# Values products of two successive units issued together in a causal attention with a mixture of experts

## The chip, the cores and the metric

The kernel runs on one NeuronCore of a Trainium2 chip. The metric is the device time of one execution in microseconds: 252.87 is the median of three runs (252.57 to 253.41). The engines are TensorE (PE; its weight loads are listed as PEld), VectorE (DVE), ScalarE (ACT), GpSimd (POOL) and SyncE (SP, which issues most DMAs).

## What is computed

The input x is 1024 tokens of 256 channels. The result is x + attention(LN(x)) + mixture(LN(x)). The attention is causal, with 16 heads of 16 channels:

```
fused = einsum('btc,fc->btf', x, W_attn)        # queries, keys, values and 8 low channels of each head
Qf = concat([ws * Q_std, where(use_ra, wr * K_low, ws * Q_low)])
Kf = concat([ws * K_std, where(use_ra, wr * Q_low, ws * K_low)])
scores = einsum('bhqd,bhkd->bhqk', Qf, Kf) / sqrt(D), masked above the diagonal
out = einsum('bhqk,bhkd->bhqd', softmax(scores), V)
return einsum('btc,oc->bto', out, W_proj)
```

The mixture has 8 experts of width 128, of which each token takes the two best of a router.

## The kernel before

The mixture of experts comes first, to about 125 us. Then come 48 units of attention, which the change touches: 4 groups g of 4 heads, and in each group 12 units i. I call unit i of a group "unit i"; over all groups it is n = 12 g + i. A unit is one block of 128 keys (kt) against a half hf of the queries (512 columns, or those from the diagonal on). Its columns are 512, 128, 256, 384 for units 0 to 3 (first half of the queries) and 512, 128, 256, 384, 512, 512, 512, 512 for units 4 to 11 (second half). HALF_ENDS holds units 3 and 11, the last of each half. Units 0 to 3 and 5 to 8 lie on the diagonal.

All engines run a list written out by hand, in order, with semaphores. For each unit:

- TensorE, `scores` (L1119): products of keys and queries into four banks STB in turn, one entry for each head of 384 or 512 columns (4 entries), or one for two heads (2 entries) where the unit has 128 or 256. Entry s waits until the exponential of entry s - 4 is done (p_done).
- ScalarE (L642): the exponential of each entry into `prob`, three buffers in turn.
- GpSimd, `keep_causal` (L504): two selects on a unit on the diagonal.
- TensorE, `values` (L1136): for each of the 4 heads `prob` times the values, with 32 columns of weights each, so that the four heads take a quarter of the array each and run beside one another. All units of a half add up in one bank, PVB. Each product of float32 operands shows as two in the trace, a first and a second round of four heads.

The exponentials need the maximum of each row, which is found a group ahead: `row_scores` (L1047) computes the scores once more in the other orientation, in three banks in turn, and VectorE takes their maxima (L839 plain, L844 with the mask; a "row" below is one such product and its maximum). The table `slot_maxima` spreads the rows of a group over units 9 to 11 of the group two before it and units 0 to 8 of the one before. Behind unit 8 VectorE joins the parts (L852), TensorE turns them (`turn_max`, L1055, in unit 9, behind its second scores), and VectorE splits the negated maxima in two (L862, L864), which SP copies into the query stack (L363). I call L1055 "the turn". `row_scores` waits for a bank that VectorE has read.

When a half is done: ScalarE copies PVB to `oraw` (`evacuate`, L627), VectorE transposes it and takes reciprocals (`normalise`, L910, L913), GpSimd weighs and splits it (`weigh_output`, L512 to L518), VectorE transposes it back (`turn_back`, L952), and GpSimd places it (`place_output`, L527). `values` of the first unit of the next half waits for the copy (o_out). In the last group there are no rows any more. There `project` (L1155) multiplies finished halves with the projection weights, in pieces (b, group) that the table PIECES assigns to units; the last pieces wait for the last halves (last_done). Behind the last unit come sums, the last normalisation and the last pieces.

In this version TensorE issues, in unit n, the scores and rows of unit n, the pieces of projection, and then the values of unit n - 1.

Of the kernel before, what the change touches and what calls it, by code (L numbers as in the profile page):

```python
# [31 lines left out]
G = H // GH  # L32
# [68 lines left out]
def entries_before(n):  # L101
# [3 lines left out]

PIECES = [[(0, 0), (0, 1)], [(0, 2)], [(1, 0)], [(1, 1)], [(1, 2), (2, 0)], [(2, 1)], [(2, 2)],
          [(0, 3), (1, 3)], [(3, 0)], [(3, 1)], [(3, 2)], []]


def half_of(n):  # L110

    return n // NATT * (T // HALF) + ATTU[n % NATT][0]
# [70 lines left out]
def block_kernel(nc, x, small, w_qk, w_vr, w_pj, w_exp, out):  # L183
    with ExitStack() as ctx:
# [227 lines left out]
        def _(pool):  # L412
# [116 lines left out]
            for n in range(G * NATT):  # L529
                if on_diagonal(n):  # L530
                    keep_causal(n)
                if n >= 3 and (n - 3) % NATT in HALF_ENDS and half_of(n - 3) < 2 * G - 2:
                    weigh_output(half_of(n - 3))
                if n >= 5 and (n - 5) % NATT in HALF_ENDS and half_of(n - 5) < 2 * G - 2:
                    place_output(half_of(n - 5))

# [11 lines left out]
        def _(act):  # L548
# [72 lines left out]
            def evacuate(n):  # L621

                m = half_of(n)
                act.wait_ge(pv_mm, n + 1)
                if m >= 2:
                    act.wait_ge(o_turn, m - 1)
                nc.scalar.activation(oraw[m % 2][:, :], PVB[:, :], ACT.Copy).then_inc(o_out, 1)  # L627
# [6 lines left out]
            for g in range(G):  # L634
                for i, (hf, kt, q0, w, wc) in enumerate(ATTU):
# [3 lines left out]
                    for e, heads in enumerate(ENTRY_HEADS[i]):  # L639
# [4 lines left out]
                                             ACT.Exp, scale=SCORE_SCALE).then_inc(p_done, 1)  # L644
                    if n > 0 and (n - 1) % NATT in HALF_ENDS:
                        evacuate(n - 1)
            act.wait_ge(proj_mm, 4)
# [5 lines left out]
        def _(dve):  # L653
# [306 lines left out]
            for g in range(G):  # L960
                for i in range(NATT):
                    maxima = slot_maxima(g, i)
                    n = g * NATT + i
                    if i and turns(g, i - 1):
                        split_max(g + 1)
                    if n >= 2 and (n - 2) % NATT in HALF_ENDS:
                        normalise(half_of(n - 2), maxima)
                    else:
                        for gi in maxima:
                            row_max(*gi)  # L970
                    if n >= 4 and (n - 4) % NATT in HALF_ENDS and half_of(n - 4) < 2 * G - 2:
                        turn_back(half_of(n - 4))
                    if turns(g, i):
# [14 lines left out]
        def _(pe):  # L988
# [173 lines left out]
            for g in range(G):  # L1162
                pe.wait_ge(row_in[g], 16 * ROW_DMAS)
                for i in range(NATT):
# [10 lines left out]
                    if g == G - 1:  # L1175
                        for b, of in PIECES[i]:
                            project(b, [of])
                    if g or i:
                        values(*divmod(g * NATT + i - 1, NATT))
            values(G - 1, NATT - 1)  # L1180
            pe.wait_ge(mix_added, 4)
# [48 lines left out]
```

## Time and profile before

| | |
|---|---|
| median of the runs | 252.87 us |
| the profiled execution | 253.34 us, span of the core 251.6 us |
| mean granted TensorE clock | 0.993 of full |
| busy: PE / PEld / DVE / ACT / POOL | 234.9 / 157.3 / 174.4 / 118.0 / 122.9 us |
| attention, from the first scores to the last values | 125.0 to 243.1 us |
| the turns of the maxima | 146.00, 177.31, 208.60 us |

The span is what the rows below count in, from 0. Products of TensorE are pipelined: a row's duration overlaps the next row's start, so distances between starts are what counts.

### The profile page before, as it was taken

What the parts mean: (1) busy time and instruction counts of PE and PEld (TensorE: products, weight loads), DVE (VectorE), ACT (ScalarE), POOL (GpSimd) and SP (SyncE); (2) the same over time, 40 slices, a digit from 0 to 9 for tenths busy, and PEclk for the clock granted to TensorE, in tenths of its full rate; (3) what the DMA queues carried; (4) which work ended last, traced back from release to release, by engine and by line L of the source; (5) the groups of instructions that cost most, each with busy time, mean ns of one, the idle gap of its engine ahead of it and who ended that gap; (6) DMA issues with size and microseconds to landing.
All of it is one profiled execution on the core that took longest, in us unless ns stands there. A gap on an engine that the chain in (4) does not pass through costs nothing.

```text
span 251.6 us, 4021 instructions
## 1 busy us (share of the span) xinstructions
PE 234.9 (93%) x1355; PEld 157.3 (62%) x1355; DVE 174.4 (69%) x514; ACT 118.0 (47%) x240; POOL 122.9 (49%) x173
## 2 busy tenths in 40 slices
PE   7769999989899999999889999999999999999993
PEld 2349876778787878788755555545555453576542
DVE  2995664477777696887679998899988996117023
ACT  2137953311202123100267757567575677785840
POOL 8268981866786985844432510456104461263100
PEclk9979999999999999999999999999999999999999
DMA  6913049959760499510000002960000000000202
GB/s 192 413 35 160 0 69 225 282 117 146 125 172 4 83 149 140 131 47 0 3 1 0 3 5 26 142 91 1 7 3 0 0 0 9 0 0 14 73 3 85
DMA packets 6990, 18.59 MB, mean 74 GB/s; under 512 B 1708, under 2 KB 2220, under 8 KB 6068
## 3 DMA queue, kind: packets, MB, share of 16 engines
q1 hardware_dynamic: 6376, 17.60, 31.4%
q10 hardware_dynamic: 592, 0.71, 0.8%
q8 instruction: 11, 0.18, 0.3%
q14 instruction: 11, 0.09, 0.1%
HBM read 10.77 MB, written 1.08 MB: 47 GB/s over the span
## 4 chain that ended last, share of the span: by engine, by line
PE 48%; DVE 22%; POOL 11%; issue 7%; ACT 6%; DMA 5%; SPq 0%; DVEq 0%; ACTq 0%; POOLq 0%
PE banks L1136 12%; PE banks L1119 10%; PE banks L1047 8%; PE banks L1069 7%; DVE banks L844 5%; DVE mx L839 4%; POOL act_t L482 4%; PE banks L1081 4%; ACT prob L642 3%; PE banks L1155 3%; PE banks L1029 3%; DMA xs<-in_x 2%; DMA cwb<-cw_scratch 2%; POOL gate_up_lo L465 2%; ACT act_t L620 1%
## 5 line engine op out<-in xcount | busy, mean ns | idle before, releaser
L642 ACT ACTIVATE prob<-banks 128x512 f32<-128x512 f32 (+2 forms) x160 | 76.8, 559 | 31.1 <-PE banks L1119 30.8
L1047 PE MATMUL banks<-k_stack,q_stack 128*128 128x512 f32 (+3 forms) x192 | 62.5, 358 | 3.2 <-DVE mx L844 1.6
L844 DVE CUSTOM_DVE_ANT_0 banks<-banks,mask_w 128x128 f32<-128x128 f32 (+3 forms) x128 | 59.4, 511 | 2.0 <-PE banks L1047 1.5
L504 POOL TENSOR_SCALAR_AFFINE_SELECT prob<-prob 128x256 f32<-128x256 f32 x64 | 25.4, 408 | 71.4 <-ACT prob L642 70.8
L1119 PE MATMUL banks<-q_stack,k_stack 128*128 128x512 f32 (+2 forms) x160 | 58.4, 404 | 0.0
L1119 PEld LDWEIGHTS banks<-q_stack,k_stack 128*128 128x128 f32 x160 | 28.6, 188 | 31.2 <-ACT prob L642 22.5
L839 DVE TENSOR_REDUCE mx<-banks 128x1 f32<-128x512 f32 x64 | 41.4, 683 | 5.0 <-PE banks L1047 4.9
L1047 PEld LDWEIGHTS banks<-k_stack,q_stack 128*128 128x128 f32 x192 | 34.7, 188 | 14.0 <-DVE mx L844 6.7
L1136 PE MATMUL banks<-prob,v_aug 128*32 128x512 f32 (+3 forms) x384 | 40.9, 497 | 1.5 <-ACT prob L642 1.1
L620 ACT ACTIVATE act_t<-banks 128x512 f32<-128x512 f32 x16 | 9.6, 599 | 48.5 <-PE banks L1069 48.5
L487 POOL TENSOR_TENSOR act_lo<-act_t,act_hi 128x512 fp32r<-128x512 f32 x15 | 19.3, 1289 | 21.6 <-DVE act_hi L827 21.6
L1069 PE MATMUL banks<-xnT_hi,gate_up_hi 128*128 128x512 f32 x64 | 25.6, 399 | 0.7 <-DVE act_t L820 0.4
L1069 PE MATMUL banks<-xnT_lo,gate_up_hi 128*128 128x512 f32 x64 | 25.1, 392 | 0.0
L1069 PE MATMUL banks<-xnT_hi,gate_up_lo 128*128 128x512 f32 x64 | 25.1, 391 | 0.0
L482 POOL TENSOR_TENSOR act_t<-act_t,cwb 128x512 f32<-128x512 f32 x16 | 20.6, 1289 | 7.8 <-DMA cwb<-cw_scratch 7.8
L813 DVE SCALAR_TENSOR_TENSOR act_t<-act_t,banks 128x512 f32<-128x512 f32 x16 | 11.0, 689 | 18.3 <-ACT act_t L620 18.3
L1081 PE MATMUL banks<-down_hi,act_hi 128*128 128x256 f32 x64 | 18.3, 285 | 0.7 <-POOL act_lo L487 0.5
L1081 PE MATMUL banks<-down_hi,act_lo 128*128 128x256 f32 x64 | 18.1, 283 | 0.0
L1081 PE MATMUL banks<-down_lo,act_hi 128*128 128x256 f32 x64 | 18.1, 283 | 0.0
L844 DVE DVE_READ_ACCUMULATOR2_ANT mx<- 128x1 f32 x128 | 17.8, 139 | 0.0
L1136 PEld LDWEIGHTS banks<-prob,v_aug 128*32 128x32 f32 x384 | 7.7, 107 | 14.0 <-ACT prob L642 7.2
L1069 PEld LDWEIGHTS banks<-xnT_hi,gate_up_hi 128*128 128x128 f32 x64 | 12.1, 188 | 3.7 <-issue 1.1
(156 smaller groups left out, 335.2 us busy)
## 6 DMA issues: line engine op xcount, KB each, us to landing
cwb<-cw_scratch SPq DMA_DIRECT2D x16, 256.0 KB, 4.8
eraw<-in_w_exp SPq DMA_DIRECT2D x4, 768.0 KB, 7.3
q_stack<-qT_hi SPq DMA_DIRECT2D x16, 128.0 KB, 4.9
k_stack<-kT_hi SPq DMA_DIRECT2D x16, 128.0 KB, 5.0
xs<-in_x SPq DMA_DIRECT2D x1, 1024.0 KB, 4.8
q_stack<-qT_lo SPq DMA_DIRECT2D x8, 128.0 KB, 4.9
k_stack<-kT_lo SPq DMA_DIRECT2D x8, 128.0 KB, 6.5
xs<-in_x SPq DMA_DIRECT2D x3, 256.0 KB, 5.1
```

Of the source, the lines that this page charges most:

```text
L482: pool.tensor_tensor(act_t[f % 3][:, :], act_t[f % 3][:, :], cwb[f % 3][:, :], ALU.mult).then_inc(act_w, 1)
L487: pool.tensor_tensor(act_s[f % 2][1][:, :], act_t[f % 3][:, :], act_s[f % 2][0][:, :], ALU.subtract).then_inc(act_lo, 1)
L504: pool.affine_select(out=part, in_=part, compare_op=ALU.is_ge, fill=0.0, base=0, pattern=[[0, 2], [1, P]], channel_multiplier=-1).then_inc ...
L620: nc.scalar.activation(act_t[f % 3][:, :], GATEB[:, :], ACT.Tanh, scale=0.5).then_inc(th_done, 1)
L642: nc.scalar.activation(prob[n % 3][:, heads[0]:heads[-1] + 1, 0:w], STB[s % 4][:, 0:len(heads) * w].rearrange("p (h q) -> p h q", h=len(he ...
L839: ins = nc.vector.tensor_reduce(mx[g % 2][:, piece, slot(heads[0]), qt:qt + 1], max_bank(g, i)[:, 0:w], AX, ALU.max)
L844: ins = nc.vector.tensor_tensor_reduce(src, src, mask_w[:, HALF - w:HALF], 1.0, MASKED, ALU.add, ALU.max, mx[g % 2][:, piece, slot(hh), qt ...
L1047: ins = nc.tensor.matmul(max_bank(g, i)[:, j * wc:(j + 1) * wc], qst[g % 3][:, slot(hh), qt * P:(qt + 1) * P], kst[g % 3][:, hh // 2, k0:k ...
L1069: ins = nc.tensor.matmul(b[:, :], egu[e % 2][a][:, at + c * P:at + (c + 1) * P], xnT[z][:, c, hf * HALF:(hf + 1) * HALF], start=(c == 0 an ...
L1081: ins = nc.tensor.matmul(MIXB[tt // 2][:, (tt % 2) * C:(tt % 2 + 1) * C], act_s[f % 2][a][:, t * P:(t + 1) * P], edn[e % 3][z][:, :], star ...
L1119: nc.tensor.matmul(STB[s % 4][:, 0:len(heads) * w].rearrange("p (h q) -> p h q", h=len(heads)), kst[g % 3][:, heads[0] // 2, kt * P:(kt + ...
L1136: ins = nc.tensor.matmul(PVB[hh * PAD:(hh + 1) * PAD, q0 - hf * HALF:HALF], vaug[:, kt, g * GH + hh, :], prob[n % 3][:, hh, 0:w], start=(k ...
```

## The change

The table of projection pieces moves those of units 6 to 10 one unit later, so that unit 6 has none and unit 11 has the last one. Each step of an output (copy, normalisation, weighing, turning back, placing) is issued one unit later. TensorE issues no values in odd units, and in even units n those of units n - 2 and n - 1 behind one another.

```diff
--- before.py
+++ after.py
@@ -103,8 +103,8 @@
     return n // NATT * sum(map(len, ENTRY_HEADS)) + sum(map(len, ENTRY_HEADS[:n % NATT]))
 
 
-PIECES = [[(0, 0), (0, 1)], [(0, 2)], [(1, 0)], [(1, 1)], [(1, 2), (2, 0)], [(2, 1)], [(2, 2)],
-          [(0, 3), (1, 3)], [(3, 0)], [(3, 1)], [(3, 2)], []]
+PIECES = [[(0, 0), (0, 1)], [(0, 2)], [(1, 0)], [(1, 1)], [(1, 2), (2, 0)], [(2, 1)], [],
+          [(2, 2)], [(0, 3), (1, 3)], [(3, 0)], [(3, 1)], [(3, 2)]]
 
 
 def half_of(n):
@@ -529,10 +529,10 @@
             for n in range(G * NATT):
                 if on_diagonal(n):
                     keep_causal(n)
-                if n >= 3 and (n - 3) % NATT in HALF_ENDS and half_of(n - 3) < 2 * G - 2:
-                    weigh_output(half_of(n - 3))
-                if n >= 5 and (n - 5) % NATT in HALF_ENDS and half_of(n - 5) < 2 * G - 2:
-                    place_output(half_of(n - 5))
+                if n >= 4 and (n - 4) % NATT in HALF_ENDS and half_of(n - 4) < 2 * G - 2:
+                    weigh_output(half_of(n - 4))
+                if n >= 6 and (n - 6) % NATT in HALF_ENDS and half_of(n - 6) < 2 * G - 2:
+                    place_output(half_of(n - 6))
 
 
         def prep_views(u, b):
@@ -642,8 +642,8 @@
                         nc.scalar.activation(prob[n % 3][:, heads[0]:heads[-1] + 1, 0:w],
                                              STB[s % 4][:, 0:len(heads) * w].rearrange("p (h q) -> p h q", h=len(heads)),
                                              ACT.Exp, scale=SCORE_SCALE).then_inc(p_done, 1)
-                    if n > 0 and (n - 1) % NATT in HALF_ENDS:
-                        evacuate(n - 1)
+                    if n > 1 and (n - 2) % NATT in HALF_ENDS:
+                        evacuate(n - 2)
             act.wait_ge(proj_mm, 4)
             nc.scalar.activation(xs[:, 6, :], out_tile(6), ACT.Copy).then_inc(out_six, 1)
             act.wait_ge(out_six, 1)
@@ -963,13 +963,13 @@
                     n = g * NATT + i
                     if i and turns(g, i - 1):
                         split_max(g + 1)
-                    if n >= 2 and (n - 2) % NATT in HALF_ENDS:
-                        normalise(half_of(n - 2), maxima)
+                    if n >= 3 and (n - 3) % NATT in HALF_ENDS:
+                        normalise(half_of(n - 3), maxima)
                     else:
                         for gi in maxima:
                             row_max(*gi)
-                    if n >= 4 and (n - 4) % NATT in HALF_ENDS and half_of(n - 4) < 2 * G - 2:
-                        turn_back(half_of(n - 4))
+                    if n >= 5 and (n - 5) % NATT in HALF_ENDS and half_of(n - 5) < 2 * G - 2:
+                        turn_back(half_of(n - 5))
                     if turns(g, i):
                         join_max(g + 1)
                     if g == G - 2 and i >= NATT - 2:
@@ -1175,9 +1175,12 @@
                     if g == G - 1:
                         for b, of in PIECES[i]:
                             project(b, [of])
-                    if g or i:
-                        values(*divmod(g * NATT + i - 1, NATT))
-            values(G - 1, NATT - 1)
+                    n = g * NATT + i
+                    if n and n % 2 == 0:
+                        values(*divmod(n - 2, NATT))
+                        values(*divmod(n - 1, NATT))
+            for i in (NATT - 2, NATT - 1):
+                values(G - 1, i)
             pe.wait_ge(mix_added, 4)
             for tt in range(4, TT):
                 nc.tensor.matmul(out_tile(tt), identf[:, :], xs[:, tt, :], start=False, stop=False, skip_group_check=True)
```

On TensorE, in units 10 and 11 of group 0 (q_stack0), with the rows of group 2 (q_stack2), the first rows here being behind the values or rows of unit 9. Before:

```order
L1136 MATMUL banks2<-prob2,v_aug 32x512 x4
L1119 MATMUL banks1<-q_stack0,k_stack0 128x512
L1047 MATMUL banks3<-k_stack2,q_stack2 128x384
...
L1119 MATMUL banks3<-q_stack0,k_stack0 128x512
L1047 MATMUL banks3<-k_stack2,q_stack2 128x512
L1136 MATMUL banks2<-prob0,v_aug 32x512 x4
L1119 MATMUL banks1<-q_stack0,k_stack0 128x512
```

The same place with the change:

```order
L1047 MATMUL banks0<-k_stack2,q_stack2 128x384
L1119 MATMUL banks1<-q_stack0,k_stack0 128x512
L1047 MATMUL banks3<-k_stack2,q_stack2 128x384
...
L1119 MATMUL banks3<-q_stack0,k_stack0 128x512
L1047 MATMUL banks3<-k_stack2,q_stack2 128x512
L1136 MATMUL banks2<-prob2,v_aug 32x512 x4
L1136 MATMUL banks2<-prob0,v_aug 32x512 x4
L1119 MATMUL banks1<-q_stack0,k_stack0 128x512
```

The values of unit 8 (prob2) have moved behind the scores and rows of unit 10, directly ahead of those of unit 9 (prob0). Between units 8 and 10 eight scores and nine rows now stand without values between them.

On VectorE, in units 7 and 8 of a middle group, ahead of the joining of the maxima (L852). Before:

```order
L839 TENSOR_REDUCE mx0<-banks3 128x1
L952 STREAM_TRANSPOSE onrm0<-ohl 128x512
L844 ISA banks0,mx0<-banks0,mask_w 128x512
...
L844 ISA banks0,mx0<-banks0,mask_w 128x512
L844 ISA mx0 128x1
L852 TENSOR_TENSOR mx0<-mx0 128x4x4
```

With the change:

```order
L839 TENSOR_REDUCE mx0<-banks3 128x1
L844 ISA banks0,mx0<-banks0,mask_w 128x512
...
L844 ISA banks0,mx0<-banks0,mask_w 128x512
L844 ISA mx0 128x1
L952 STREAM_TRANSPOSE onrm0<-ohl 128x512
L852 TENSOR_TENSOR mx0<-mx0 128x4x4
```

The transpose of an output (onrm) stands behind the four masked rows of unit 8 instead of ahead of them.

On TensorE, in units 10 and 11 of the last group. Before:

```order
L1119 MATMUL banks3<-q_stack0,k_stack0 128x512
L1155 MATMUL banks0<-projT_hi,qT_hi 128x256
...
L1155 MATMUL banks0<-projT_lo,qT_hi 128x256
L1136 MATMUL banks2<-prob0,v_aug 32x512 x4
L1119 MATMUL banks1<-q_stack0,k_stack0 128x512 x2
...
L1119 MATMUL banks3<-q_stack0,k_stack0 128x512
L1136 MATMUL banks2<-prob1,v_aug 32x512 x4
L1136 MATMUL banks2<-prob2,v_aug 32x512 x4
```

With the change:

```order
L1136 MATMUL banks2<-prob2,v_aug 32x512 x4
L1136 MATMUL banks2<-prob0,v_aug 32x512 x4
L1119 MATMUL banks1<-q_stack0,k_stack0 128x512 x2
...
L1119 MATMUL banks3<-q_stack0,k_stack0 128x512
L1155 MATMUL banks0<-projT_hi,qT_hi 128x256
...
L1155 MATMUL banks0<-projT_lo,qT_hi 128x256
L1136 MATMUL banks2<-prob1,v_aug 32x512 x4
L1136 MATMUL banks2<-prob2,v_aug 32x512 x4
```

The last piece of projection (projT with qT) stands behind the last scores instead of ahead of the values of unit 9. The last two blocks of values were behind one another before as well.

## Rows read from the trace of the kernel before

**Rows 1.** The page: busy time, and the weight loads of the values (busy, mean ns, idle).

```profile
PE 234.9 (93%) x1355; PEld 157.3 (62%) x1355; DVE 174.4 (69%) x514; ACT 118.0 (47%) x240; POOL 122.9 (49%) x173
L1136 PEld LDWEIGHTS banks<-prob,v_aug 128*32 128x32 f32 x384 | 7.7, 107 | 14.0 <-ACT prob L642 7.2
```

**Rows 2.** Stretches: us, busy by PE, PEld, DVE, ACT, POOL; clock; DMA share, GB/s.

```profile
125.00:146.00 21.00, 20.13 (x128) 11.23 (x126) 18.11 (x51) 14.72 (x32) 8.59 (x20) 1.00 0.00 1
146.00:177.31 31.31, 30.66 (x185) 16.52 (x186) 28.03 (x89) 20.29 (x43) 10.88 (x24) 1.00 0.37 53
```

**Rows 3.** Chain of waits behind the last turn: start, us, what.

```profile
211.47 0.99 PE banks L1136 x8
212.47 1.12 PE banks L1119 x4
```

**Rows 4.** Order of time, PE: start, us, engine, line; in brackets the idle time before.

```profile
152.23 0.50 PE L1119 MATMUL banks<-q_stack,k_stack 128*128 128x512 f32 x1
152.57 0.40 PE L1047 MATMUL banks<-k_stack,q_stack 128*128 128x512 f32 x1
...
166.66 0.45 PE L1047 MATMUL banks<-k_stack,q_stack 128*128 128x384 f32 x1 [0.21 <-DVE mx L839]
167.03 0.85 PE L1136 MATMUL banks<-prob,v_aug 128*32 128x384 f32 x8
```

**Rows 5.** Order of time, PE, windows inside one block of values.

```profile
235.83 1.06 PE L1136 MATMUL banks<-prob,v_aug 128*32 128x512 f32 x8
236.28 0.61 PE L1136 MATMUL banks<-prob,v_aug 128*32 128x512 f32 x4
```

**Rows 6.** Order of time, DVE, group 1.

```profile
151.06 0.60 DVE L844 CUSTOM_DVE_ANT_0 banks<-banks,mask_w 128x384 f32<-128x384 f32 x1
151.58 0.73 DVE L844 CUSTOM_DVE_ANT_0 banks<-banks,mask_w 128x512 f32<-128x512 f32 x1
...
153.01 0.70 DVE L844 CUSTOM_DVE_ANT_0 banks<-banks,mask_w 128x512 f32<-128x512 f32 x1 [0.65 <-PE banks L1047]
...
156.08 1.89 DVE L839 TENSOR_REDUCE mx<-banks 128x1 f32<-128x512 f32 x3 [0.47 <-PE banks L1047]
...
159.62 0.71 DVE L910 STREAM_TRANSPOSE oturn<-oraw 128x512 f32<-128x512 f32 x1 [0.65 <-ACT oraw L627]
```

**Rows 7.** Order of time, group 0, DVE and PE.

```profile
128.19 0.33 DVE L844 CUSTOM_DVE_ANT_0 banks<-banks,mask_w 128x128 f32<-128x128 f32 x1
...
128.44 0.69 DVE L839 TENSOR_REDUCE mx<-banks 128x1 f32<-128x512 f32 x1
...
128.83 1.06 PE L1136 MATMUL banks<-prob,v_aug 128*32 128x512 f32 x8 [0.59 <-ACT prob L642]
...
130.60 0.69 DVE L839 TENSOR_REDUCE mx<-banks 128x1 f32<-128x512 f32 x1 [1.48 <-PE banks L1047]
```

**Rows 8.** Order of time, ACT: copy of a half, and exponentials of units.

```profile
158.92 0.60 ACT L627 ACTIVATE oraw<-banks 128x512 f32<-128x512 f32 x1 [0.96 <-PE banks L1136]
159.42 0.65 ACT L642 ACTIVATE prob<-banks 128x256 f32<-128x256 f32 x2
...
221.51 1.64 ACT L642 ACTIVATE prob<-banks 128x384 f32<-128x384 f32 x4 [0.34 <-PE banks L1119]
...
240.02 2.06 ACT L642 ACTIVATE prob<-banks 128x512 f32<-128x512 f32 x4 [0.53 <-PE banks L1119]
```

**Rows 9.** Order of time, PE, last group.

```profile
217.59 0.50 PE L1119 MATMUL banks<-q_stack,k_stack 128*128 128x256 f32 x2
...
239.42 1.20 PE L1119 MATMUL banks<-q_stack,k_stack 128*128 128x512 f32 x4
...
242.13 1.07 PE L1136 MATMUL banks<-prob,v_aug 128*32 128x512 f32 x8 [0.52 <-ACT prob L642]
```

**Rows 10.** The copies of negated maxima: order of time on SP, and DMA issues.

```profile
209.54 2.75 SPq L363 DMA_DIRECT2D q_stack<-negm  x4
...
q_stack<-negm SPq DMA_DIRECT2D x4, 8.0 KB, 2.0
```

## The prediction

> **What bounds the kernel now.** I read the busy line of the page first, then the stretches of the attention, then the chain of waits, then the rows around single values products. TensorE is busy 93% of the span [rows 1], but that is a mean: in one full group of heads, 31.3 us long, VectorE is busy 28.03 us, ScalarE 20.29 and GpSimd 10.88, all at the full granted clock [rows 2]. So in groups 0 to 2 there are two near bounds. VectorE has 31.31 - 28.03 = 3.28 us of waiting in a group, and TensorE alternates between running on (VectorE then waits for its rows [rows 6]) and waiting for VectorE to free one of the three banks of row scores (the row product at 166.66 [rows 4]). After the last turn of maxima at 208.60 there are no row scores left; TensorE runs on, one unit in 0.99 + 1.12 us [rows 3], and ScalarE's four exponentials of a unit take 2.06 us [rows 8]: nearly the same.
>
> **What a switch to values and back costs.** Four scores and one block of values take 2.12 us in steady state (211.47 to 213.59 is 0.99 + 1.12 and a rounding) [rows 3]. The scores are 0.23 each: the 1.12 is 0.43 for the first and three of 0.23. The block's length grows by 0.21 per 128 columns (1.06 at 512 columns, 0.85 at 384 [rows 4, 5]), so 512 columns stream in 0.85. 2.12 - 0.92 - 0.85 = 0.35 us is fixed: 0.15 inside the block, 0.11 on the first score behind it (0.34 to the next product at 152.57 instead of 0.23 [rows 4]), 0.09 ahead of it. A second block behind the first should pay none of it: inside a block the second round of four heads, on the same columns of the array and with weights of its own, starts 0.45 after the first (235.83, 236.28 [rows 5]), which is its streaming; the weight loads of 0.107 each [rows 1] don't show. Two 512-column units then take 0.15 + 1.70 = 1.85. No two blocks stand back to back in this trace without a wait (the last two are parted by 0.52 for ScalarE [rows 9]), so the saving of a pair lies between nothing and 0.35; I take 0.35, as the round inside a block is the nearest row.
>
> The Trainium skill, "TensorE: Matmul & The Clock Gate", Part 3, The mechanism, speaks against this: a weight load overlaps products in flight only where it goes to other rows of the array, and here all use all 128 rows. By that rule each of the two rounds of the second block would also pay its weight load, and the saving would shrink to 0.35 - 0.21. The 0.45 of the second round speaks against the rule here; what it would do to the time is rival (4).
>
> The change merges 23 of 24 pairs (the last two blocks were adjacent), so 23 x 0.35 = 8.05 us of TensorE's time go. If TensorE alone set the pace, that would be 244.8. It doesn't; so stage by stage.
>
> **Group 0 (to the turn at 146.0).** Here the block of unit 0 waits 0.59 for ScalarE, and behind it VectorE waits 1.48 for the rows of unit 2 [rows 7]. Afterwards the scores and rows of unit 2 stand ahead of that block, and the 1.48 goes. In its place come a wait behind the pair 0+1 (VectorE is done with the row at 128.44 at 130.60 - 1.48 = 129.12, the third row of unit 2 is placed at 129.18, values at 129.60, 1.21 of values for 512 and 128 columns, 0.28 for a first score of 384 and 0.44 to VectorE's next row at 131.54, against the end of three rows of 0.60 at 130.92: 0.6), the like of it behind 2+3 (0.55), 0.1 for the evacuation, and the 0.68 at the start stays. That is 1.93 against 21.00 - 18.11 = 2.89 [rows 2]: **-1.0 us**.
>
> **Groups 1 and 2 (two periods of 31.3).** VectorE's work is the same, only later: the two transposes of an output each move one unit, and the second now stands between the rows of unit 8 and the joining of the maxima; so the period is 28.03 plus its waits. TensorE can be three rows ahead. Behind the pair 8+9: a bank is seen free 0.06 after its row (the last values start 0.05 behind the end of the exponentials, 242.13 against 240.02 + 2.06 [rows 8, 9]); from such a late row to the values 0.42 (0.37 at 384 columns [rows 4], which is 0.10 more than a product in stride would take, and 0.05 for 512); pair 1.85; first score to row 0.34; row to VectorE 0.44 (152.57 to 153.01 [rows 4, 6]): 3.11. VectorE covers with two rows of 384 columns at 0.52 (151.06 to 151.58) and one masked of 512 at 0.65: 1.69. **Wait 1.4**, was 0.65 [rows 6]. Behind 10+11: 0.06 + 0.37 + 1.85 + 0.22 (a first score of half the columns) + 0.44 = 2.94, cover one row of 0.60 (three in 1.89 [rows 6]) and two of 0.50 (two heads of 0.25 each, 128.19 to 128.44 [rows 7]): **1.3**; before, 0.47 ahead of these rows and 0.65 for the output copy behind them [rows 6]. Then the output copy: it now stands behind the exponentials of unit 1, so 0.45 from the score to ScalarE (as the 0.44 to VectorE), 0.65 of exponentials, and 0.70 from the copy's start to VectorE's transpose (158.92, 159.62 [rows 6, 8]); VectorE has only one row of 0.60 meanwhile: **0.55**. The pairs 2+3, 4+5 and 6+7 are small (1.21 each); there three rows and a transpose cover about 2.3 to 2.5 us, and the way round costs as much: nothing. The turn itself stays at 0.4. Sum 3.65 against 3.28: **+0.35 a group, +0.7 for both**. TensorE's 2.1 us saved per group end up as its own waits for banks. If the second block saved nothing, the two pairs ahead of VectorE's waits would cost 0.35 more each, 2.1 us over the three groups, and the seven pairs of the last stretch 2.45: 4.6 us more, the far bound.
>
> **After the turn at 208.60 (call it 0).** TensorE and ScalarE now alternate more coarsely: after a pair the first unit's exponentials start 0.60 behind its first score (239.42, 240.02 [rows 8, 9]), and the second unit's scores can't be ahead of them by more than four entries. Step by step, with 2.06 for four exponentials, 1.64 at 384 columns, 0.65 for two of 256 and 0.50 to 0.60 for a copy [rows 8], 0.06 from a release to a product, and the 0.10 for a product that starts after a wait: the fourth score of unit 10 waits for the fourth exponential of unit 9 (1.63) to 1.69; pair 8+9 from 2.11; scores of unit 11 at 3.97; exponentials 4.57 to 6.63; the fourth score of unit 0 at 6.69, eight projections 0.94, pair 10+11 at 8.06, scores of unit 1 at 9.92. Before, 217.59 - 208.60 = 8.99 [rows 9]: 0.93 behind. The small units win it back: pair 0+1 from 11.75, unit 3 at 12.96; pair 2+3 from 16.53, unit 5 at 17.74; there the values of unit 4 wait about 0.4 for the copy of the half (evacuation 18.85 to 19.45), unit 7 at 20.72; unit 8 waits 0.45 for exponentials; pair 6+7 from 24.29, unit 9 at 25.50; unit 10 waits 0.7; pair 8+9 from 29.12; scores of unit 11 at 30.97 against 239.42 - 208.60 = 30.82 [rows 9]. The last piece of projection is now behind these scores and is covered by their 2.06 us of exponentials (0.47 plus 1.0 of values); without that cover it would cost 0.47. From there to the end nothing differs. **+0.15 us**, where six savings of 0.35 and the 0.47 are eaten by ScalarE's starts. Without the 0.10 per late product it would be -0.26.
>
> **Costed at nothing.** GpSimd's share of an output and its placing move one unit; it is busy 10.88 of 31.3 [rows 2]. The piece (2,2) that needs the last placed half is moved one unit too. The four small transfers of negated maxima go out from 0.94 after the turn for 2.75 us and land 2.0 after each [rows 10], by 5.1 or a little later; the next group's first scores stand 8.7 us after the turn in a middle group, and at 5.1 in the last one, where a landing 0.3 later hides behind the exponentials those scores wait for.
>
> **Sum.** -1.0 + 0.7 + 0.15 = -0.15 us: 253.34 of the profiled execution (251.6 span and 1.74 around it) becomes 253.2, and the median of the runs, 0.47 lower than that one, 252.87 becomes **252.7**. Each of the waits is good to 0.2 or 0.3 and there are about fifteen; for this case I give 251.5 to 253.9. What a measurement of this kernel can tell from no change is about 0.3%, 0.76 us.
>
> **Rivals.** (1) VectorE is not starved, since TensorE's saved time lets it run three rows ahead at each pair: then groups 1 and 2 shrink by 2.1 each, and -1.0 - 4.2 + 0.15 gives 247.8. For it: VectorE's 3.28 us of waits are all on TensorE or ScalarE. Against: 1.69 of cover for 3.11. (2) The tail keeps its savings, because exponentials and scores fit as now: seven pairs and the piece, 7 x 0.35 + 0.47 = 2.9 off, 249.7. For it: ScalarE still waits 0.34 and 0.53 in the two units shown [rows 8]; against: 2.06 of exponentials beside 2.12 of TensorE's unit leave no room for a start that comes 0.6 late once in two units. (3) The copy of an output half decides. There is one bank for values; units 0 and 4 can't start before the copy, which has one unit more of exponentials ahead of it. In the middle groups my walk has it ready just 0.1 ahead of both. If it is late by 0.4, 0.3 is lost at each of the seven places: 2.1 us, 254.8. It decides from about 0.2 late. For it: the 0.65 wait for the copy at 159.62 [rows 6]; against: rows are placed in front of those blocks, which delay TensorE as well. (4) The second block pays its weight loads, 0.107 for each of two rounds [rows 1]: 0.21 at two pairs of each of three groups and at seven in the tail, 13 x 0.21 = 2.7, 255.4. The second round's start [rows 5] is against it.
>
> **Chances.** Forecast 0.66 (of it 0.18 faster by over 0.3%, 0.43 within, 0.05 slower, since the 0.10 of a late product is taken at every wait), rival 1 0.08, rival 2 0.07, rival 3 0.11, rival 4 0.08. Faster 0.33, within 0.43, slower 0.24. The range reaches from rival 2 to rival 3, 249.7 to 254.8, and leaves out rivals 1 and 4.
>
> **What would show it.** The pair in one block of about 1.85 us and 0.34 to the next product; VectorE's 1.48 at 130.6 gone and the turn of group 0 near 145.0; periods between turns near 31.7, with waits of 1.3 to 1.4 of VectorE behind the pairs 8+9 and 10+11; from the last turn to the last scores near 31.0, with ScalarE idle 0.6 to 0.9 behind each pair. I am wrong if VectorE's waits in a middle group fall below 3 us, if the pair takes over 2.0, or if the copy of an output is what ends TensorE's wait at units 0 and 4.

## The result and the profile after

| | before | after |
|---|---|---|
| median, 18 runs of each | 252.70 us (252.19 to 254.39) | 252.06 us (251.19 to 252.72) |
| ratio | | 0.9959, 95% interval 0.9942 to 0.9976 |
| span of the profiled execution | 251.6 us | 249.8 us |
| first score to first turn (group 0) | 20.99 | 19.82 |
| turn to turn (groups 1 and 2) | 31.31, 31.29 | 31.20, 31.20 |
| last turn to the end of the last values | 34.53 | 34.90 |
| first score to the end of the last values | 118.12 | 117.12 |

By the ratio the change gains 0.41%, about 1.04 us (0.6 to 1.5 by the interval); the two medians lie 0.64 apart. The attention of the two profiles differs by 1.00, inside that interval. Their spans differ by 1.8, of which 0.84 lies ahead of the first score (125.01 and 124.17), in code that the change doesn't touch; that part varies from execution to execution (it is at 125.38 in e9 below), so each stage is measured from its own first instruction here.

The page's busy line, which answers to [rows 1]; then the stretches by group, as [rows 2] (us, busy by PE, PEld, DVE, ACT, POOL, clock, DMA):

```profile
PE 234.0 (94%) x1355; PEld 156.9 (63%) x1355; DVE 174.0 (70%) x514; ACT 116.9 (47%) x240; POOL 122.8 (49%) x173
```

```profile
124.17:143.99 19.82, 19.56 (x128) 11.52 (x126) 17.80 (x51) 14.44 (x32) 8.00 (x20) 1.00 0.00 0
143.99:175.19 31.20, 30.65 (x185) 16.49 (x185) 27.54 (x89) 20.53 (x43) 10.89 (x25) 1.00 0.38 54
```

TensorE's busy time in a middle group is as before (30.65 against 30.66), though half of the switches to values are gone: a product's row (0.40 below) is longer than the distance to the next (0.24), so short waits for a bank hide in the busy time. What did change is VectorE: 27.54 us of work in place of 28.03.

TensorE around the first pair of 512-column units, as [rows 4] (start, us, engine, line):

```profile
148.95 1.92 PE L1136 MATMUL banks<-prob,v_aug 128*32 128x512 f32 x16
150.80 0.50 PE L1119 MATMUL banks<-q_stack,k_stack 128*128 128x512 f32 x1
151.14 0.40 PE L1047 MATMUL banks<-k_stack,q_stack 128*128 128x512 f32 x1
151.38 0.39 PE L1119 MATMUL banks<-q_stack,k_stack 128*128 128x512 f32 x1
```

Sixteen products from 148.95 to 150.80, 1.85 us, and 0.34 to the next product. The second block pays no switch.

VectorE's waits in group 0, as [rows 7], and then all those in group 1 that are over 0.1 us, as [rows 6] (in brackets the idle time and who ended it):

```profile
130.69 0.43 DVE L844 CUSTOM_DVE_ANT_0 banks<-banks,mask_w 128x256 f32<-128x256 f32 x1 [0.62 <-PE banks L1047]
135.71 0.57 DVE L844 CUSTOM_DVE_ANT_0 banks<-banks,mask_w 128x384 f32<-128x384 f32 x1 [0.51 <-PE banks L1047]
138.81 1.89 DVE L839 TENSOR_REDUCE mx<-banks 128x1 f32<-128x512 f32 x3 [0.16 <-PE banks L1047]
...
144.31 0.28 DVE L862 TENSOR_SCALAR negm<-banks 32x128 fp32r<-32x128 f32 x1 [0.38 <-PE banks L1055]
151.58 0.70 DVE L844 CUSTOM_DVE_ANT_0 banks<-banks,mask_w 128x512 f32<-128x512 f32 x1 [1.44 <-PE banks L1047]
158.30 0.69 DVE L839 TENSOR_REDUCE mx<-banks 128x1 f32<-128x512 f32 x1 [1.32 <-PE banks L1047]
159.40 0.71 DVE L910 STREAM_TRANSPOSE oturn<-oraw 128x512 f32<-128x512 f32 x1 [0.40 <-ACT oraw L627]
```

In group 0 the wait of 1.48 has become 0.62. In group 1 there were seven such waits, 3.09 us in all; now there are four, 3.54 us in all, and the two long ones stand where the pairs 8+9 and 10+11 hold TensorE.

The end of VectorE's work for the next group's maxima, at the second turn of each kernel (175.19 and 177.31). Before, with the transpose (L952) ahead of the masked rows:

```profile
176.26 0.73 DVE L844 CUSTOM_DVE_ANT_0 banks<-banks,mask_w 128x512 f32<-128x512 f32 x1
176.91 0.14 DVE L844 DVE_READ_ACCUMULATOR2_ANT mx<- 128x1 f32 x1
177.08 0.17 DVE L852 TENSOR_TENSOR mx<-mx 128x16 f32<-128x16 f32 x1
```

After, with the transpose between them and the joining (L852):

```profile
173.72 0.74 DVE L844 CUSTOM_DVE_ANT_0 banks<-banks,mask_w 128x512 f32<-128x512 f32 x1
174.37 0.15 DVE L844 DVE_READ_ACCUMULATOR2_ANT mx<- 128x1 f32 x1
174.37 0.71 DVE L952 STREAM_TRANSPOSE onrm<-ohl 128x512 f32<-128x512 f32 x1
175.00 0.14 DVE L852 TENSOR_TENSOR mx<-mx 128x16 f32<-128x16 f32 x1
```

From the start of the last masked row to the joining it was 0.82, which is 0.17 more than the 0.65 from one masked row to the next: the read-out of the maximum (0.14) stands alone there, and 0.03 passes before the joining. After the change the read-out (174.37) runs beside the transpose.

TensorE in the last group, as [rows 9], from the turn at 206.39:

```profile
208.62 1.92 PE L1136 MATMUL banks<-prob,v_aug 128*32 128x512 f32 x16
210.47 1.20 PE L1119 MATMUL banks<-q_stack,k_stack 128*128 128x512 f32 x4
211.91 1.77 PE L1119 MATMUL banks<-q_stack,k_stack 128*128 128x512 f32 x4 [0.25 <-DMA q_stack<-negm]
...
216.43 0.50 PE L1119 MATMUL banks<-q_stack,k_stack 128*128 128x256 f32 x2
...
226.08 1.28 PE L1136 MATMUL banks<-prob,v_aug 128*32 128x512 f32 x16 [0.33 <-ACT oraw L627]
...
237.58 1.20 PE L1119 MATMUL banks<-q_stack,k_stack 128*128 128x512 f32 x4
```

The scores of unit 1 stand 10.04 behind the turn (216.43 - 206.39), where they stood 8.99 [rows 9]: 1.05 lost by then. From there to the end it takes 24.86 instead of 25.54: 0.68 won back. ScalarE in the same stretch, as [rows 8]:

```profile
206.07 4.03 ACT L642 ACTIVATE prob<-banks 128x512 f32<-128x512 f32 x8 [1.42 <-PE banks L1119]
211.06 4.03 ACT L642 ACTIVATE prob<-banks 128x512 f32<-128x512 f32 x8 [0.97 <-PE banks L1119]
```

It runs through the exponentials of two units and then waits for scores that stand behind a pair, 1.0 to 1.4 in these rows and 0.92 to 1.82 over the whole stretch.

### The profile page after: what moved, and what is told of

Same layout as the page of the kernel before. It is cut to its first block, busy times and chain, and to the rows that moved or that the text cites. A ratio compares the mean times of both kernels' runs of the same rounds, so it can differ in the third digit from the quotient of the medians.

```text
span 249.8 us, 4021 instructions
## 1 busy us (share of the span) xinstructions
PE 234.0 (94%) x1355; PEld 156.9 (63%) x1355; DVE 174.0 (70%) x514; ACT 116.9 (47%) x240; POOL 122.8 (49%) x173
## 4 chain that ended last, share of the span: by engine, by line
PE 42%; DVE 23%; DMA 10%; POOL 10%; issue 7%; SPq 4%; ACT 3%; DVEq 0%; POOLq 0%; ACTq 0%
PE banks L1136 11%; PE banks L1119 10%; PE banks L1047 9%; DVE banks L844 6%; DMA cwb<-cw_scratch 5%; DVE mx L839 4%; POOL act_t L482 4%; PE banks L1069 3%; PE banks L1155 3%; PE banks L1029 2%; DMA xs<-in_x 2%; PE banks L1081 2%; POOL act_lo L487 2%; SPq L340 2%; POOL gate_up_lo L465 2%
## 5 line engine op out<-in xcount | busy, mean ns | idle before, releaser
L1047 PE MATMUL banks<-k_stack,q_stack 128*128 128x512 f32 (+3 forms) x192 | 66.1, 376 | 3.5 <-DVE mx L844 1.9
L1119 PE MATMUL banks<-q_stack,k_stack 128*128 128x512 f32 (+2 forms) x160 | 57.2, 399 | 0.2 <-DMA q_stack<-negm 0.2
L1047 PEld LDWEIGHTS banks<-k_stack,q_stack 128*128 128x128 f32 x192 | 34.2, 188 | 23.8 <-DVE mx L844 12.9
L839 DVE TENSOR_REDUCE mx<-banks 128x1 f32<-128x512 f32 x64 | 40.9, 680 | 4.1 <-PE banks L1047 3.9
L1136 PE MATMUL banks<-prob,v_aug 128*32 128x512 f32 (+3 forms) x384 | 36.1, 492 | 0.4 <-ACT oraw L627 0.3
L1136 PEld LDWEIGHTS banks<-prob,v_aug 128*32 128x32 f32 x384 | 10.2, 109 | 16.4 <-issue 7.2
```

The lines of the kernel that those rows point to most:

```text
L839: ins = nc.vector.tensor_reduce(mx[g % 2][:, piece, slot(heads[0]), qt:qt + 1], max_bank(g, i)[:, 0:w], AX, ALU.max)
L1047: ins = nc.tensor.matmul(max_bank(g, i)[:, j * wc:(j + 1) * wc], qst[g % 3][:, slot(hh), qt * P:(qt + 1) * P], kst[g % 3][:, hh // 2, k0:k ...
L1119: nc.tensor.matmul(STB[s % 4][:, 0:len(heads) * w].rearrange("p (h q) -> p h q", h=len(heads)), kst[g % 3][:, heads[0] // 2, kt * P:(kt + ...
L1136: ins = nc.tensor.matmul(PVB[hh * PAD:(hh + 1) * PAD, q0 - hf * HALF:HALF], vaug[:, kt, g * GH + hh, :], prob[n % 3][:, hh, 0:w], start=(k ...
```

## The experiments

The expectations speak of **theory A**, formed on reading the two traces: the change gains where one wait goes, the 1.48 us of group 0, and in VectorE's slightly shorter work; the rest of what TensorE saves comes back as waits, for the three banks of rows in the middle groups and for ScalarE in the last. Against it stand the rivals that each expectation names, above all that the pairs pay everywhere. Each profile's stages are counted as in the table above, and each ratio is to the kernel before on the same chip.

**e1: the kernel before with only unit 0's values moved behind unit 2.**

```diff
-                    if g or i:
-                        values(*divmod(g * NATT + i - 1, NATT))
+                    n = g * NATT + i
+                    if n == 2:
+                        values(0, 0)
+                    if n > 1:
+                        values(*divmod(n - 1, NATT))
```

> The kernel before, with one edit: the values of unit 0 of group 0 are issued behind the scores and rows of unit 2, directly ahead of those of unit 1; all else as before, outputs too. Theory A (the gain is the wait of 1.48 us of VectorE at the start of group 0, which goes): from the first score to the first turn 20.99 becomes 19.9 to 20.3, the later periods stay at 31.3, the time falls by 0.7 to 1.1 us (ratio 0.9955 to 0.997). Theory B (the gain is the sum of TensorE's saved switches over all pairs): one of 23 pairs, at most 0.35 us, ratio 0.9985 to 1.000.

Ratio 0.9969 (0.9952 to 0.9986). VectorE's wait and the stretches of groups 0 and 1:

```profile
131.34 0.43 DVE L844 CUSTOM_DVE_ANT_0 banks<-banks,mask_w 128x256 f32<-128x256 f32 x1 [0.62 <-PE banks L1047]
```

```profile
124.82:145.09 20.27, 19.99 (x127) 11.35 (x125) 18.18 (x51) 14.63 (x32) 8.51 (x20) 1.00 0.01 1
145.09:176.39 31.30, 30.65 (x186) 16.55 (x186) 28.02 (x89) 20.28 (x43) 10.85 (x24) 1.00 0.37 53
```

One merged pair of 24 brings 0.72 in group 0 and 0.78 of the 1.00 over the attention; everything behind it stays as it was. Theory A holds here.

**e2: after, with the joining of the maxima issued ahead of `turn_back`.** This asks whether the transpose now in front of the joining costs its 0.65.

```diff
-                    if n >= 5 and (n - 5) % NATT in HALF_ENDS and half_of(n - 5) < 2 * G - 2:
-                        turn_back(half_of(n - 5))
                     if turns(g, i):
                         join_max(g + 1)
+                    if n >= 5 and (n - 5) % NATT in HALF_ENDS and half_of(n - 5) < 2 * G - 2:
+                        turn_back(half_of(n - 5))
```

> The changed kernel, with the joining of the maxima issued ahead of the transpose of an output behind unit 8, instead of behind it. Theory A (VectorE's work and waits set the period of groups 1 and 2): the turn comes 0.4 us sooner, the transpose fills the 0.38 us in which VectorE waits for the turn, less 0.15 to 0.2 for a drain that is no longer hidden; periods 31.20 become 30.8 to 31.0, time 0.5 to 1.0 us below the changed kernel, ratio to before 0.992 to 0.994. Theory B (TensorE sets it): TensorE's list is unchanged, 0 to 0.1 us, ratio as of the changed kernel, 0.996.

Ratio 0.9943 (0.9915 to 0.9970); periods 30.91 and 30.92, the end from the last turn 35.27.

```profile
144.90:175.81 30.91, 30.53 (x186) 16.51 (x186) 27.61 (x90) 20.43 (x42) 10.90 (x24) 1.00 0.38 55
```

The 0.38 behind the turn is gone, since the transpose fills it. A period falls by 0.29, less than the 0.38. Group 0 ends 0.35 sooner (19.47), but in the last group the earlier turn finds ScalarE not yet done, so 0.37 comes back there (the pair 8+9 starts 2.58 behind the turn instead of 2.23). Over the attention that is 0.55 less than after. So the place of the turn alone moves about 0.35 between the first stage and the last; the periods of groups 1 and 2 don't depend on it.

**e3: after, with the copy of a half on ScalarE one unit earlier again.**

```diff
-                    if n > 1 and (n - 2) % NATT in HALF_ENDS:
-                        evacuate(n - 2)
+                    if n > 0 and (n - 1) % NATT in HALF_ENDS:
+                        evacuate(n - 1)
```

> The changed kernel, with the copy of a finished half issued on ScalarE ahead of the exponentials of units 1 and 5, instead of behind them (as in the kernel before). Theory A (VectorE's waits set the period): the wait of 0.40 us for the copy in groups 1 and 2 and TensorE's 0.33 us in the last group go; periods 30.8 to 31.0, the last stretch 0.2 to 0.4 shorter, in all 0.6 to 1.2 us below the changed kernel. Rival: the exponentials of units 1 and 5 come 0.5 us later and the values of units 0 and 1 wait for them instead: no change within 0.3 us.

Ratio 0.9896 (0.9865 to 0.9927). The period:

```profile
144.10:174.76 30.66, 30.10 (x185) 16.45 (x185) 27.33 (x89) 20.33 (x43) 10.86 (x25) 1.00 0.39 55
```

VectorE's 0.40 for the copy goes, a period falls by 0.54 (0.33 of it idle time, 0.21 work), and the end by 0.39 (34.51), where TensorE's 0.33 at unit 4 is gone. 1.52 us less over the attention than after, more than expected: delaying the copy cost the change more than its whole gain of 1.00.

**e4: after, with four banks for rows and three for scores up to unit 9 of group 2**, where the rows end; behind that, four for scores again. It tests whether the banks hold the pairs back. Two lines of the edit; the waits of TensorE and ScalarE follow the new banks:

```diff
-(7, 0, 1)[(n - IN_MIXTURE) % 3]
+(7, 0, 1, 6)[(n - IN_MIXTURE) % 4]
...
+(2, 3, 4)[s % 3] if s < FOUR_FROM else (6, 2, 3, 4)[...]
```

> The changed kernel, with four banks for row scores and three for scores up to unit 10 of group 2, from there four for scores. Theory A (the waits of 1.44 and 1.32 us behind the pairs 8+9 and 10+11 are VectorE running out of three rows): one more row of 0.5 to 0.6 us covers, both waits fall to 0.7 to 0.9, periods 31.20 become 30.0 to 30.4, time 1.5 to 3 us below the changed kernel. Rival: three score banks hold TensorE back by as much: periods 31.0 to 31.5, no gain.

Ratio 0.9831 (0.9799 to 0.9864).

```profile
150.53 0.70 DVE L858 CUSTOM_DVE_ANT_0 banks<-banks,mask_w 128x512 f32<-128x512 f32 x1 [0.91 <-PE banks L1061]
156.66 0.69 DVE L853 TENSOR_REDUCE mx<-banks 128x1 f32<-128x512 f32 x1 [0.73 <-PE banks L1061]
```

```profile
143.46:173.15 29.69, 28.74 (x185) 16.70 (x185) 27.24 (x89) 20.28 (x44) 10.90 (x25) 1.00 0.40 56
```

The two long waits fall from 1.44 and 1.32 to 0.91 and 0.73, by about one row each, and a period by 1.5, more than expected: VectorE's work fell too, from 27.54 to 27.24. The banks were what held the pairs back.

**e8: the kernel before with the same four banks, without pairs.** The same edit as in e4.

> The kernel before, values one at a time, with four banks for row scores and three for scores up to unit 9 of group 2. Theory A (without pairs TensorE is ahead of VectorE's rows only now and then; its own switches are then the bound, so the fourth bank helps little without the pairs): periods 30.6 to 31.2, 0.3 to 1.5 us below the kernel before. Rival (the fourth bank gives the gain by itself, the pairs have no part in it): periods 29.7 to 30.2, 3 us or more below the kernel before, ratio 0.988 or less.

Ratio 0.9889 (0.9863 to 0.9915).

```profile
145.09:175.15 30.06, 29.41 (x186) 16.28 (x186) 27.78 (x89) 20.29 (x43) 10.84 (x24) 1.00 0.39 56
```

A miss for theory A: the period is in the range of its rival, the ratio just short of the rival's 0.988. The fourth bank is worth 1.25 a period without pairs and 1.5 with them, so it is mostly a gain of its own. On top of it the change brings 1.57 over the attention (115.66 to 114.09), without it 1.00.

**e5: after, with the values of the last group one at a time and its copies earlier.** Theory A located the loss of the last group in its pairs.

```diff
-                    if n > 1 and (n - 2) % NATT in HALF_ENDS:
-                        evacuate(n - 2)
+                    late = 1 if n >= (G - 1) * NATT else 2
+                    if n >= late and (n - late) % NATT in HALF_ENDS:
+                        evacuate(n - late)
...
-                    if n and n % 2 == 0:
+                    if n > (G - 1) * NATT:
+                        values(*divmod(n - 1, NATT))
+                    elif n and n % 2 == 0:
...
-            for i in (NATT - 2, NATT - 1):
-                values(G - 1, i)
+            values(G - 1, NATT - 1)
```

> The changed kernel, with the values of the last group (from unit 1 on) issued one unit at a time behind the scores of the next unit, and its two copies a unit earlier, as in the kernel before; pairs stay in the other groups. Theory A (in the last stretch the pairs make ScalarE start late, which eats their saved switches): the stretch from the last turn to the end falls from 43.4 to 42.8 to 43.1, time 0.3 to 0.6 us below the changed kernel, ratio about 0.994. Theory B (saved switches are the gain everywhere): it rises by five or six of 0.35, 1.5 to 2 us, ratio 1.002 to 1.004.

A miss: ratio 0.9976 (0.9955 to 0.9997), and the end from the last turn is 35.02, no better than 34.90. TensorE's early rows here (the lines are one further down):

```profile
206.73 0.28 PE L1056 MATMUL banks<-identf,mx 128*32 128x128 f32 x1 [0.20 <-DVE mx L853]
...
208.95 1.93 PE L1137 MATMUL banks<-prob,v_aug 128*32 128x512 f32 x16
...
216.76 0.50 PE L1120 MATMUL banks<-q_stack,k_stack 128*128 128x256 f32 x2
```

Unit 1 stands 10.03 behind the turn, as after (10.04). The 1.05 is lost before the last group's own values: at the pairs 8+9 and 10+11 of group 2, which run behind the turn. From unit 1 on, the pairs take 24.86 and the single blocks 24.99. But this run also has the early copies, and with those the pairs take 24.48 (e3, 34.51 - 10.03): at equal copies the pairs of the last group gain 0.51. That made **theory C**: only the two pairs of group 2 lose.

**e9: after, with the values of units 8 to 11 of group 2 single.** TAIL is 3.

```diff
-                    if n and n % 2 == 0:
+                    if (G - 1) * NATT - TAIL <= n <= (G - 1) * NATT:
+                        values(*divmod(n - 1, NATT))
+                    elif n and n % 2 == 0:
```

> The changed kernel, with the values of units 8 to 11 of group 2 issued one unit at a time behind the scores of the next unit; pairs everywhere else. Theory C (the last stretch lost its 0.4 us at the pairs 8+9 and 10+11 of group 2, units of 512 columns without rows between them, where ScalarE starts late; the pairs of the last group cost nothing): scores of unit 1 of the last group stand 9.0 us behind the last turn instead of 10.0, the stretch from the last turn to the end of the values is 33.8 to 34.1 instead of 34.9, time 0.8 to 1.1 us below the changed kernel, ratio 0.992. Rival (the loss lies in the whole of the last stretch, wherever ScalarE alternates with pairs): the pairs of the last group lose it again, 34.6 to 34.9, 0 to 0.3 us.

Ratio 0.9930 (0.9903 to 0.9957).

```profile
207.62 0.28 PE L1055 MATMUL banks<-identf,mx 128*32 128x128 f32 x1 [0.20 <-DVE mx L852]
...
208.30 1.06 PE L1136 MATMUL banks<-prob,v_aug 128*32 128x512 f32 x8
209.90 6.33 ACT L642 ACTIVATE prob<-banks 128x512 f32<-128x512 f32 x12 [0.54 <-PE banks L1119]
...
216.63 0.50 PE L1119 MATMUL banks<-q_stack,k_stack 128*128 128x256 f32 x2
```

Unit 1 is at 9.01, and the end at 33.89: 1.01 less than after, with everything ahead of it unchanged (periods 31.21 and 31.20). Theory C holds. Behind the last turn no rows are left, and with single blocks ScalarE runs twelve exponentials without a stop (209.90), where in after it ran eight and then waited 0.97.

**e11: the kernel before with only `turn_back` and `place_output` one unit later.** This isolates the transpose in front of the joining, without a pair.

```diff
-                if n >= 5 and (n - 5) % NATT in HALF_ENDS and half_of(n - 5) < 2 * G - 2:
-                    place_output(half_of(n - 5))
+                if n >= 6 and (n - 6) % NATT in HALF_ENDS and half_of(n - 6) < 2 * G - 2:
+                    place_output(half_of(n - 6))
...
-                    if n >= 4 and (n - 4) % NATT in HALF_ENDS and half_of(n - 4) < 2 * G - 2:
-                        turn_back(half_of(n - 4))
+                    if n >= 5 and (n - 5) % NATT in HALF_ENDS and half_of(n - 5) < 2 * G - 2:
+                        turn_back(half_of(n - 5))
```

> The kernel before, with only the transpose back and the placing of an output issued one unit later; values one at a time. Theory D (of the 0.49 us by which VectorE's busy time in a group fell, about 0.2 come from the transpose that stands between the last row and the joining and hides its drain): busy time 28.03 becomes 27.8 to 27.9, periods 31.1 to 31.2, 0.2 to 0.6 us in all, ratio 0.998 to 0.999. Rival (it fell only because VectorE starts anew less often, 4 waits instead of 7): busy time 28.0, periods 31.3, ratio 1.000.

Ratio 0.9994 (0.9975 to 1.0013): no difference in the total clear of the noise; the attention of the profile is 0.30 shorter. By stage:

```profile
145.40:176.31 30.91, 30.11 (x186) 16.55 (x186) 27.84 (x89) 20.28 (x43) 10.88 (x25) 1.00 0.38 55
```

```profile
229.13 0.39 PE L1155 MATMUL banks<-projT_hi,kT_hi 128*128 128x256 f32 x1 [0.29 <-DVE kT_hi L939]
```

A period falls by 0.40, more than expected: 0.19 of it VectorE's work (28.03 to 27.84) and 0.21 its idle time (3.28 to 3.07). In the last group 0.36 comes back, 0.29 of it at the piece of projection in unit 6, which now waits for the later half; the change moves that piece one unit as well, and doesn't pay this.

**e6, e7 and e10: the edits together.** e6 is after with those of e2, e3 and e4 (four banks for scores from unit 11 of group 2); e7 adds the single values of the last group as in e5; e10 adds instead the edit of e9.

> The changed kernel with the three edits together: joining ahead of the transpose, the copies of a half a unit earlier, four row banks (four score banks again from unit 11 of group 2). Theory A: the waits are different ones, so the gains add: 0.3 + 0.5 + 1.5 us in a period and 0.4 in the last stretch; periods 29.0 to 29.3, time 4 to 5 us below the changed kernel, ratio to before 0.976 to 0.980. Rival: TensorE becomes the bound (26.4 us of work in a group, by 28.5 less six switches of 0.35, without any wait) or three score banks do: periods stay at 29.6, ratio 0.983.

> The three edits and the values one at a time in the last group. Theory A: as the three edits, and 0.3 to 0.6 us less in the last stretch: the fastest of all, ratio 0.974 to 0.978. Theory B (switches): 1.5 to 2 us slower than the three edits alone.

> The three edits (joining ahead of the transpose, copies a unit earlier, four row banks) and the values of units 8 to 11 of group 2 one at a time. Theory C: 0.8 to 1.1 us below the three edits alone, ratio to before 0.971 to 0.973, the fastest here. Rival: the four score banks start at unit 11 of group 2 in this kernel, and single values leave the scores of units 9 and 10 waiting for three banks: no gain, 0.975.

| | ratio (95%) | median, us | periods | end from the last turn |
|---|---|---|---|---|
| e6 | 0.9751 (0.9723 to 0.9779) | 246.85 | 29.08, 29.07 | 35.06 |
| e7 | 0.9780 (0.9752 to 0.9808) | 247.66 | 29.06, 29.08 | 35.55 |
| e10 | 0.9732 (0.9707 to 0.9757) | 246.00 | 29.05, 29.06 | 34.19 |

The three edits nearly add up: 4.95 us less than after over the attention, where they take off 0.55, 1.52 and 3.03 one by one. e7 missed: single values in the last group cost 0.49 at the end. e10 is the fastest kernel of the study, 2.7% below the kernel before. VectorE's only two waits over 0.1 us in group 1 are the 0.91 and 0.73 that e4 has.

## Why the prediction was right or wrong

The predicted 252.7 us is 0.6 above the measured 252.06; the range holds it. That says little, as the range is 2.4 us wide: the forecast gave -0.15 us, the runs -1.04 by their ratio, and "within 0.3%" was called likeliest where the change came out 0.41% faster, with an interval that begins at 0.24%. By terms of the sum, with the stages of the profile:

| step | predicted | measured |
|---|---|---|
| a pair of 512 columns; to the next product | 1.85; 0.34 | 1.85; 0.34 |
| group 0 | -1.0 | -1.17 |
| VectorE's waits in a middle group | 1.4, 1.3, 0.55, 0.4 = 3.65 | 1.44, 1.32, 0.40, 0.38; all idle time 3.66 |
| VectorE's work in a middle group | 28.03, as before | 27.54 |
| groups 1 and 2 | +0.35 each | -0.11, -0.09 |
| after the last turn | +0.15 | +0.37 |
| sum | -0.15 | -1.00 |

**The step that failed** is "VectorE's work is the same, only later". The mechanism around it was right: TensorE's saving comes back as VectorE's waits behind the pairs 8+9 and 10+11, at the sizes worked out (31.20 - 27.54 = 3.66). But the period is the work plus the waits, and the work fell by 0.49, so the periods are 31.20 where 31.7 was named. Two groups are mis-sized by 0.46 and 0.44, 0.90 in all; the other two stages miss by -0.17 and +0.22, which nearly cancel, and 0.85 is left between the sums.

The work fell because VectorE stops less often. Two instructions in a sequence overlap: a plain row takes 0.69 alone and adds 0.60 in a sequence [rows 6, 7], and the read-out of a masked row (0.14) runs beside the instruction behind it. Where VectorE stops, that end stands alone and counts as work, however short the stop. In group 1 of after and of e3:

```profile
167.91 0.14 DVE L844 DVE_READ_ACCUMULATOR2_ANT mx<- 128x1 f32 x1
168.05 0.71 DVE L910 STREAM_TRANSPOSE oturn<-oraw 128x512 f32<-128x512 f32 x1
```

```profile
167.55 0.14 DVE L844 DVE_READ_ACCUMULATOR2_ANT mx<- 128x1 f32 x1
167.55 0.71 DVE L910 STREAM_TRANSPOSE oturn<-oraw 128x512 f32<-128x512 f32 x1
```

In after the transpose starts when the read-out ends, with no idle time to be seen; in e3, where the copy is earlier, the two start together. The table counts all places in the period of group 1 where an instruction starts no sooner than the one before has ended, besides the two behind the turn (L862, L864) that all six kernels have:

| | before | e11 | e8 | after | e3 | e4 |
|---|---|---|---|---|---|---|
| stops | 9 | 8 | 7 | 5 | 3 | 3 |
| VectorE's work | 28.03 | 27.84 | 27.78 | 27.54 | 27.33 | 27.24 |

Group 2 has the same 9 in before and 5 in after. Against the mean of e3 and e4 each further stop costs 0.11 to 0.13, between the 0.09 of a plain row and the 0.14 of a read-out. The change has four stops fewer, and that is the 0.49. One of them is the read-out ahead of the joining, which the late transpose covers.

e11 shows what the term hid. Without pairs the late transpose takes a period to 30.91; with pairs and the later copy it is 31.20. So beside it the rest of the change costs a middle group 0.29, near the +0.35 of the forecast, and the moved transpose, costed at nothing, pays for it.

**Group 0** went as worked out: the 1.48 went, 0.62 and 0.51 came for the 0.6 and 0.55. It gained 0.17 more than predicted: the work fell here too, from 18.11 to 17.80, against 2.02 of idle time where 1.93 was predicted. How much of the gain falls to this stage and how much to the last depends on the place of the turn (0.35 in e2). e1 shows that the first pair alone makes 0.72 of it.

**After the turn** the walk held to 0.13 up to unit 3 (pair 8+9 at 2.23 for 2.11, unit 11 at 4.08 for 3.97, unit 1 at 10.04 for 9.92), to 0.18 up to unit 7 (pair 2+3 at 16.70 for 16.53), and to 0.22 to the end (unit 11 at 31.19 for 30.97). The first 0.12 is there at the first pair and stays. "A landing 0.3 later hides behind the exponentials" missed in place: the scores of unit 0 wait 0.25 for the negated maxima, but in e3, which has no such wait, unit 1 stands at 10.03 too, so it costs nothing. What the prediction expected of ScalarE there, idle 0.6 to 0.9 behind a pair, missed: it was 0.92 to 1.82. e9 shows where the stretch loses, at the pairs 8+9 and 10+11: 1.01 of it, which the prediction had in its 0.93 behind at unit 1.

**The rivals.** (1) VectorE not starved: no, 1.44 and 1.32. (2) The tail keeps its savings: from unit 1 on it kept 0.68, of which 0.47 could be the hidden piece. With the early copies the pairs there are worth about 0.5 (0.49 in e7, 0.51 between e5 and e3), less than the 2.9 of this rival. (3) The copy decides: it ended TensorE's wait, a named sign of being wrong, at one place, unit 4 of the last group, with the 0.33 for which the walk had about 0.4; in the middle groups it delays VectorE (0.40), not TensorE. e3 shows that it nevertheless costs 1.5 us by all its ways. (4) The second block pays its weight loads: no, 1.85. The Trainium skill, "TensorE: Matmul & The Clock Gate", Part 3, The mechanism, says that a weight load overlaps products in flight only on other rows of the array; the 1.85 on the same rows disagrees with that sentence. The same section also lets a load into a background weight buffer go ahead, which would fit; no run here shows whether that is the way.

## What to carry to other kernels

Before merging two blocks of products to save a switch, count how many buffers the engine fed between them has: the merged pair is one gap in its supply, and with three banks an estimated 2.1 us saved a group came back as waits, while a fourth bank was worth more than the merge. Try the pairs stretch by stretch: undoing the two behind the last turn gained 1.0 us, undoing those of the last group lost 0.5, though ScalarE waits behind the pairs in both. When the period of the limiting engine is taken as its work plus its waits, read its work again too: how often the engine stops, even for a few hundredths, moved it by 0.49 us.

## What was not expected of the hardware

The read-out of a masked row on VectorE runs beside whatever independent instruction follows it, a row or a transpose (both start at 174.37), though both are issued to the same engine. It stands alone for 0.14 where VectorE has to wait, or where the next instruction needs its result, as the joining does at 177.08. So VectorE's busy time is not a fixed sum of work: the same 89 instructions in a period took 28.03, 27.84, 27.54 and 27.33 us in before, e11, after and e3, with 9, 8, 5 and 3 stops.
